# Weight splitting on GpSimd moved around the first layer's routing in a two-layer gated attention and expert kernel

## The diff under test

The two experts that were split behind the routing's power are split before it, one of them (expert 3) ahead of the first round of keys and the rest behind the second. The first four pieces of the second layer get a wait for the first layer's choice (`r_sel`) in front of them. No instruction is added or taken away but for the wait.

```diff
@@ ffn_pool
             if l == 0:
+                at_least(pl, r_sel[0], 0, 1)
                 split_items(pl, 0, FIRST_ITEMS)
             at_least(pl, r_ids[l], 0, 1)
@@
-        KEYS_EXPERT = (0, 3, 4)
+        KEYS_EXPERT = (0, 4, 5)
@@ split_layer0
             for j in range(2):
                 split_experts0(pl, KEYS_EXPERT[j], KEYS_EXPERT[j + 1])
                 keys_pool(pl, j)
-            split_experts0(pl, KEYS_EXPERT[2], E[0] - 2)
+            split_experts0(pl, KEYS_EXPERT[2], E[0])
@@ the GpSimd program
             inverse_deviation(0)
             split_layer0(pl)
             inverse_deviation(1)
-            split_experts0(pl, E[0] - 2, E[0])
             ffn_pool(pl, 0)
```

## What the kernel has to compute

```python
x = x + tanh(g_xattn[0]) * L0_xattn(layernorm(x), ctx, Wq, Wg, bg, Wkv, Wo)
x = x + tanh(g_ffn[0])   * L0_ffn(layernorm(x), router_w, w_gate, w_up, w_down, ...)   # 8 experts, top 2
x = x + tanh(g_xattn[1]) * L1_xattn(layernorm(x), ctx, Wq, bq, Wkv, bkv, Wp, bp)
x = x + tanh(g_ffn[1])   * L1_ffn(layernorm(x), router_w, gate_w, up_w, down_w, ...)   # 16 experts, top 4

def L0_ffn(x):
    shared = (silu(x @ sw_gate) * (x @ sw_up)) @ sw_down
    probs = softmax(x @ router_w.T)
    top_w, top_i = top_k(probs, 2);  top_w /= sum(top_w)
    h = silu(einsum('th,ehi->eti', x, w_gate)) * einsum('th,ehi->eti', x, w_up)
    routed = einsum('eth,te->th', einsum('eti,eih->eth', h, w_down), combine(top_w, top_i))
    return routed + sigmoid(x @ shared_gate_w)[:, None] * shared
```

## Where the time went without the edit

| what | value |
|---|---|
| median of three runs | 1047.76 us |
| profiled execution, its own time | 1046.73 us |
| its span in the trace | 1045.0 us |
| granted TensorE clock, mean | 0.832 |
| busy PE / DVE / ACT / POOL | 833.7 / 753.4 / 460.6 / 643.0 us |
| chain that ended last, by engine | PE 37%, POOL 21%, DVE 15%, issue 10%, ACT 5%, POOLq 5%, DVEq 4% |

### One profiled run, no edit

One profiled execution on the slowest core, in us unless ns is written; L12 is line 12 of the kernel. 1 busy time (PEld: TensorE's weight loads), 2 busy tenths in 40 slices (PEclk: granted clock), 3 DMA queues, 4 the chain that ended last, 5 costly groups with the idle time before them and its releaser, 6 DMA issues.

```text
span 1045.0 us, 21035 instructions
## 1 busy us (share of the span) xinstructions
PE 833.7 (80%) x6928; PEld 575.7 (55%) x6929; DVE 753.4 (72%) x1527; ACT 460.6 (44%) x993; POOL 643.0 (62%) x851
## 2 busy tenths in 40 slices
PE   4489758689999977777776777876869999999675
PEld 2257544467755534455454545554447888885343
DVE  5778668467667687787977978885876777765564
ACT  3445244233322366676666666753403443432121
POOL 4486863466356778887888888641025444424774
PEclk8689869799999956776976867685959999999898
DMA  7021124144322100000100000002003444433433
GB/s 258 21 82 31 56 79 123 53 141 158 115 83 87 35 22 14 23 15 15 43 29 29 27 4 1 2 1 82 6 23 120 129 143 130 141 113 101 128 115 92
DMA packets 55444, 75.04 MB, mean 72 GB/s; under 512 B 11068, under 2 KB 46656, under 8 KB 55360
## 3 DMA queue, kind: packets, MB, share of 16 engines
q1 hardware_dynamic: 44992, 44.82, 13.2%
q0 software_dynamic: 10368, 29.14, 9.9%
HBM read 51.45 MB, written 22.49 MB: 71 GB/s over the span
## 4 chain that ended last, share of the span: by engine, by line
PE 37%; POOL 21%; DVE 15%; issue 10%; ACT 5%; POOLq 5%; DVEq 4%; DMA 2%; SPq 1%; ACTq 0%
PE PS L256 22%; POOL sb_xnf L656 7%; DVE sb_slotv L1303 4%; PE PS L703 2%; POOL sb_xnf L631 2%; PE PS L732 2%; POOL sb_wk L1606 2%; PE PS L679 2%; PE PS L1178 2%; PE PS L1188 1%; ACT sb_wk L1262 1%; POOL sb_region L1412 1%; PE PS L1099 1%; PE PS L359 1%; POOL sb_wkh L1606 1%
## 5 line engine op out<-in xcount | busy, mean ns | idle before, releaser
L631 POOL DMA_INDIRECT sb_xnf<-token_table,sb_ids x120 | 115.8, 965 | 173.5 <-DVE sb_ids L565 87.0
L256 PE MATMUL PS<-sb_region,sb_wkh 88*128 (+1 forms) x1440 | 209.9, 296 | 3.8 <-DVE sb_wa L886 1.8
L1303 DVE TENSOR_REDUCE sb_slotv<-PS 128x1 f32<-128x512 f32 x256 | 163.6, 680 | 52.1 <-PE PS L1178 51.8
L256 PEld LDWEIGHTS PS<-sb_region,sb_wkh 88*128 88x128 f16 (+1 forms) x1440 | 140.6, 99 | 49.2 <-issue 7.0
L656 POOL DMA_INDIRECT sb_xnf<-slot_table,sb_place x96 | 95.7, 996 | 68.9 <-DMA slot_table<-sb_wa 39.6
L256 PE MATMUL PS<-sb_xnT,sb_sgu 128*128 128x512 f16 x528 | 125.0, 389 | 1.1 <-DVE sb_lg L434 0.6
L679 PE MATMUL PS<-sb_sdn,sb_wkh 128*128 128x256 f16 (+1 forms) x576 | 77.0, 287 | 33.3 <-DVE sb_wkh L846 18.8
L1262 ACT ACTIVATE sb_wk<-PS,sb_slotv 128x512 f32<-128x512 f32 x128 | 86.9, 686 | 36.1 <-DVE sb_slotv L1303 32.2
L761 ACT ACTIVATE sb_wk<-PS 128x512 f32<-128x512 f32 (+1 forms) x48 | 28.6, 596 | 144.0 <-PE PS L256 144.0
L1606 POOL TENSOR_SCALAR sb_wk<-sb_wk 128x512 f32<-128x512 f32 x128 | 79.6, 622 | 18.8 <-ACT sb_wk L1262 9.7
L679 PEld LDWEIGHTS PS<-sb_sdn,sb_wkh 128*128 128x128 f16 (+1 forms) x576 | 56.4, 102 | 57.3 <-DVE sb_wkh L846 27.8
(11 more groups left out here) (281 smaller groups left out, 1822.7 us busy)
## 6 DMA issues: line engine op xcount, KB each, us to landing
slot_table<-sb_wa SPq DMA_DIRECT2D x60, 256.0 KB, 2.6
sb_stg<-gu SPq DMA_DIRECT2D x24, 352.0 KB, 2.9
sb_stg<-dn SPq DMA_DIRECT2D x24, 176.0 KB
token_table<-sb_xnf SPq DMA_DIRECT2D x16, 256.0 KB, 3.4
sb_stg<-sgu SPq DMA_DIRECT2D x8, 352.0 KB, 6.8
sb_x_sb<-x SPq DMA_DIRECT2D x1, 2048.0 KB, 12.0
out<-sb_x_sb SPq DMA_DIRECT2D x16, 128.0 KB, 2.2
sb_xnf<-token_table,sb_ids POOLq DMA_INDIRECT x120, 2.9
```

The lines of the kernel that those rows point to most:

```text
L256: last = nc.tensor.matmul(out_, lhs(i, c), rhs(j, c), start=(c == 0 and n == 0 and not begun), stop=(c == C - 1 and n == 2 and not more))
L631: nc.gpsimd.indirect_dma_start(xg[l][:, 2 * (g % XR) + n, :], None, xw[l][:, :], bass.IndirectOffsetOnAxis(ap=ids[:, 2 * g + n:2 * g + n + ...
L1303: nc.vector.tensor_reduce(h_nb[u][:, h:h + 1], PS[:, 2 * u + h, :], AX, ALU.max, negate=True).then_inc(h_max, 1)
```

## Measured

New time over old: 1.0032, so close to no change.

The changed kernel is slower: 1050.77 us median (1046.59 to 1060.38, 42 runs) against 1048.63 us (1040.10 to 1057.21, 42 runs) of the kernel before beside it. The ratio is 1.0032, 95% interval 1.0017 to 1.0047, which is 3.4 us of 1048.6 (1.8 to 4.9 by the interval; the two medians as they stand are 2.1 us apart). Single runs of either kernel spread by more than that, so the cause is looked for in marks inside the traces: the routing's power on GpSimd, the end of the choice on VectorE, and the first gather on GpSimd.

The account below looks back on a forecast made before the run. In the first routing the prediction took waits through VectorE, ScalarE and TensorE as the bound, so moving splits pays only through VectorE: 1.7 + 2 - 2, nearly 2 us gained. Predicted 1045.5 us, range 1041.5 to 1049.5.

Parts of the forecast that it names:

- GpSimd's passes holding up VectorE's short operations: First routing: GpSimd's passes seem to delay short VectorE operations; the choice's last took 1.60 us, a similar-sized reduction 0.28.
- strongest way to a slower end: Expert 7 unfinished when the variances are: the power slips 2 us, collisions behind the choice cost 4, giving about 1050 us.
- I put that at 2 us lost: Behind the choice, the four pieces' 13.6 us on GpSimd fall on VectorE's weights, bases and slots, costing 2 us.
- Two experts fit ahead of the power without moving it: On GpSimd, two experts fit idle times of 4.44 and 7.78 us ahead of the power, leaving about 1.5.
- 1.7 us gained at the normalising: Scaled means to first reduction: 16.1 us in the first layer, 14.4 in the second with GpSimd idle; 1.7 saved.
- 2 us gained at the choice: The choice on VectorE (157 to 167.2 us) sheds 2 us more, TensorE's products hiding the rest.
- The gathers are not held by the pieces: On GpSimd the four pieces end about 178 us, well before the list, so the gathers are not held.

## Looking back

### Why the prediction was wrong

The prediction was 1045.5 us, with a range of 1041.5 to 1049.5; 1050.77 us was measured, and slower instead of slightly faster (the change is within the 0.5% that had been given a chance of 0.80). Of the distance 0.9 us is the kernel before itself: 1048.63 us beside the changed kernel, 1047.76 when the prediction was made. Its mechanism, GpSimd's passes holding up VectorE's short operations, was right, and one term of its sum was mis-sized, which turned the sign. The time of its strongest way to a slower end, about 1050 us, came out, but not by that way: the power was to slip by 2 us and the collisions to cost 4; the power slipped by 0.06 us, and the collisions cost 5.9.

**The main cause.** The change puts the 12 GpSimd passes over the second layer's first four pieces (14.2 us, 164.5 to 178.7) onto the stretch in which VectorE computes weights, bases and slots behind the choice. Nine of VectorE's operations there, most of them short, each wait for the end of a whole GpSimd instruction, 5.9 us in sum. With the passes left out and all else of the change kept, the token gather started 50.60 us behind the routing's power instead of 57.06 (54.08 before the change), and the kernel took 0.9967 of the time before (0.9936 to 0.9998) instead of 1.0032. With the wait for the choice added alone, the gather was 4.9 us later than before and the ratio 1.0050 (1.0025 to 1.0076). The end of the choice splits the distance from the power to the gather, and the second part tells the kernels apart (one profiled execution of each):

| kernel | power to choice's end, us | choice's end to gather, us |
|---|---|---|
| before | 29.57 | 24.51 |
| changed | 26.46 | 30.60 |
| changed, the four pieces' passes left out | 26.16 | 24.44 |
| experts moved, no wait | 26.95 | 24.44 |
| wait alone | 28.06 | 30.94 |
| changed, each pass cut into two | 26.32 | 29.21 |

**The step that failed: "I put that at 2 us lost".** This is the price of the four pieces behind the choice. It was an estimate without a row behind it, and it stood level with the 2 us gained at the choice. Measured, it was 5.9 us of stretched operations, and 6.1 us between the choice's end and the gather. Two things were missed.

- Behind the choice nothing hides a loss, unlike within it. Before, eight operations of the choice lost 4.0 us in sum. Of these 1.9 us fell on the choice's first half, behind which VectorE waits for ScalarE and TensorE in any case: that wait was 0.95 us before and 3.60 after. Only the second half's 2.1 us counted, as the prediction had it. Behind the choice VectorE's idle time is 0.46 us once and 0.16 us now and then, so all of the 5.9 us count. The prediction did say that there was hardly any idle time, and did not draw the price from it.
- The price depends on the length of GpSimd's instructions, not of VectorE's. Five of the nine operations that were held take 0.25 us or less by themselves; one of 8 columns took 1.03 us instead of 0.17. The twelve passes (8 of 0.78 and 4 of 1.52 us) sum to 12.3 us. If VectorE waits only while a pass is under way, that bounds what it can lose to them; 5.9 us, about half of the bound, was lost. The bound could have been read from the trace of the kernel before, and it was over three times the 3.7 us of gain that were forecast.

**Two experts fit ahead of the power without moving it.** Right: the power started 0.06 us later, with 0.84 us to spare (1.5 had been forecast). With the experts moved and the wait left out, the gather came 2.7 us earlier than before.

**1.7 us gained at the normalising.** Right at its end: the choice began 1.73 us earlier. But part of it did not last. TensorE's first products of the shared expert began 1.73 us earlier too, and VectorE got their result only 1.0 us earlier (161.23 against 162.22). The windows of one us show where the rest went: in the trace after, TensorE's granted clock is 0.50 of full speed, the 1.2 GHz level, up to 160 us, and 1.00, the 2.4 GHz level, only from 161 us.

```profile
160.00:161.00 1.00, 1.00 (x5) 0.43 (x4) 0.00 (x0) 0.40 (x1) 0.00 (x0) 0.71 0.00 0
161.00:162.00 1.00, 1.00 (x7) 0.41 (x5) 0.69 (x1) 0.98 (x2) 0.00 (x0) 1.00 0.00 0
```

and before, one window and the products:

```profile
160.00:161.00 1.00, 1.00 (x5) 0.39 (x4) 0.92 (x2) 0.00 (x0) 0.92 (x2) 0.66 1.04 336
...
156.99 9.75 PE L256 MATMUL PS<-sb_xnT,sb_sgu 128*128 128x512 f16 x36 [0.27 <-DVE sb_lg L434]
```

(The first three columns are the stretch, its length and TensorE's busy time; the third figure from the end is the granted clock.) The clock in the three windows from 159 to 162 us is 0.50, 0.71 and 1.00 after and 0.50, 0.66 and 1.00 before, although before the products had begun 1.73 us later. So the 36 products took 10.55 us instead of 9.75. This may be chance and not a price of the earlier start: with the experts moved and no wait the products began at 156.66 us and the clock was at 0.64 in the window from 159 to 160 us and full from 160; with the wait alone they began at 156.67 and the clock was at 0.78 in the window from 161 to 162 us and full from 162. They took 9.44 and 10.28 us. With one profiled execution of each kernel, the part ahead of the choice's end is uncertain by about that much, 0.8 us; the part behind it hardly (30.60 and 30.94 us with the whole passes there, 24.44 to 24.51 without).

**2 us gained at the choice.** Right: its second half lasted 4.24 us before (163.00 to 167.24, without the last comparison) and 2.18 after, 2.06 us less, where the prediction had a reduction of 2 (against 4.0 us that GpSimd's passes took from the whole choice, the rest hidden as it said). Together with the 1.0 us that was left at 161.23 this makes the 3.05 us by which the choice ended earlier; 3.7 had been forecast.

**The gathers are not held by the pieces.** Right: GpSimd was done 16.3 us ahead of the list. The measured terms sum to 3.05 - 5.9, 2.85 us slower, of the 3.04 by which the gather came later. The ratio, 3.4 us (1.8 to 4.9), says that the delay reached the end about whole. That the two profiled spans differ by the same, 3.2 us, is partly luck: from the first gather to the end of the span the six profiled executions took 853.0 (before), 853.2 (after) and up to 861.3 us (with the wait alone).

**What the trace says of the mechanism.** VectorE's operations that were stretched (1.03 against 0.17 us and 1.57 against 0.29 among them) ended 0.01 to 0.55 us behind the end of a GpSimd pass; those with an input in PSUM (0.67 to 0.69 us at 512 columns, beside a pass or not) and the reductions were not stretched. The Trainium skill, page "SBUF — State Buffer", section "Who interferes with whom", describes a port pair that VectorE and GpSimd share: whoever issues first has it for the whole instruction and the other is blocked, where VectorE's operation runs in a two-port mode, or has two inputs in SBUF while GpSimd's reads SBUF. By that rule each such collision costs VectorE the rest of the pass. The trace agrees, but for a little: the short operations ended 0.01 to 0.15 us behind the pass, which is less than they take by themselves.

**What stays open.** For the kernel with the experts ahead and no wait, a gain in the whole time was not shown (0.9995, 0.9963 to 1.0027), though its gather was 2.7 us early. From the first token gather to the first gather of results the six profiled executions took 101.5 (before and after the change) to 103.6 us, and this was not traced further. Nor was any kernel profiled more than once here, so that differences of a few tenths in the marks are not told from chance.

### What to carry to other kernels

Work moved off one critical stretch lands on another: before moving it, count on the new stretch the VectorE operations that read two SBUF tensors or are plain SBUF-to-SBUF scalings (here one of 16 columns took 0.63 us instead of 0.17), and price each at up to the rest of the longest GpSimd instruction, not at its own length. Then ask where VectorE waits for someone else anyway: there stretches are free, and the place for GpSimd's long passes is ahead of such a wait or beside work from PSUM, not a chain in which VectorE is idle for 0.16 us at a time. If passes have to run beside such a chain, shorter instructions can help a little: passes cut in two nearly halved the longest stretch here (1.28 to 0.68 us), but they lasted 17.7 us instead of 14.2, reached 17 operations instead of 9, and brought the gather forward by 1.5 us, with no gain that the ratio shows.

### What the runs showed of the hardware

- A VectorE operation of 8 columns (0.17 us) took 1.03 us, one of 128 columns (0.29 us) 1.57 us, ending 0.01 and 0.13 us behind the GpSimd pass under way. Cutting the passes in two cut the longest stretch from 1.28 to 0.68 us.
- The hold goes both ways: in the changed kernel a GpSimd scaling of 0.78 us took 1.30 us and a subtraction of 1.52 us took 1.77 us beside VectorE's subtractions, which had begun 0.01 and 0.79 us earlier.
- TensorE's clock rose to the full level within the window from 160 to 161 us both before and after (means 0.66 and 0.71), although its products had begun 1.73 us earlier after the change; with the passes left out they began at 154.49 us, the clock was at 0.99 in the window from 159 to 160 us, and they took 10.16 us. In two kernels whose products began within 0.01 us of each other (156.66 and 156.67 us) the clock was full from 160 us in one and from 162 us in the other. So the start of the products alone does not set the rise.
